# Window attention: scores and V on small TensorE tiles, tokens in patch order, low keys on VectorE

## What was changed

The host lays the tokens out in window order, rolled, so that two groups come in one contiguous transfer into a ring of two; the image buffers, the wrapped columns and the strided token copies of GpSimd go, and its token work is two instructions a group instead of four. The queries are spread by ScalarE alone, into 32 columns a window, and each window's scores are eight matmuls on 32x32 tiles of the array (four tiles, high and low keys). V is computed straight from the tokens on 128x32 tiles (four tiles, high and low weights, 16 moving columns), into two alternating banks; the replication goes. The low keys are subtracted by VectorE from PSUM instead of by GpSimd from a float32 copy, and that copy goes from ScalarE. The products with V stay as they are. The stages are listed in a new order, the low part of the output one step later, V one step earlier, and the attention has no loops: all steps are written out.

```diff
+        def load_tokens(eng, pair):
+            if pair >= RING:
+                eng.wait_ge(S["xs_lo"], 2 * (pair - RING) + 2)
+            b, at = pair * 2 // ABB, pair * 2 % ABB * AT
+            first = min(2, ABB - pair * 2 % ABB)
             for half in range(2):
-                eng.dma_start(img[C * half:C * half + C, slot, at * WD:(at + hi - lo) * WD],
-                              x[b, :, lo:hi, :].rearrange("c y x -> c (y x)")).then_inc(S[name], 16)
...
-        def place_queries(eng, g):
...
-            for h in range(SENT):
-                rows = slice(h * QROWS, (h + 1) * QROWS)
-                eng.dma_start(qx[g % 2][rows, :, h, :], q_s[rows, :].rearrange("p (w q) -> p w q", q=WIN))\
-                    .then_inc(S["qx_placed"], 16)
+                dst = xf[C * half:C * half + C, pair % RING, :]
+                eng.dma_start(dst[:, 0:first * AT], x[b, :, at:at + first * AT]).then_inc(S[f"x{pair % RING}"], 16)
...
# GpSimd
-                for ip in range(2):
-                    nc.gpsimd.tensor_copy(dst(0, ip), rows(0, ip)).then_inc(S["xs_ready"], 1)
-                pool.wait_ge(S["xs_ready"], g * 2 + 2)
-                for ip in range(2):
-                    nc.gpsimd.tensor_tensor(dst(C, ip), rows(C, ip), dst(C, ip), ALU.subtract).then_inc(S["xs_lo"], 1)
+                nc.gpsimd.tensor_copy(xs[u][:, :], src).then_inc(S["xs_hi"], 1)
+                pool.wait_ge(S["xs_hi"], g + 1)
+                nc.gpsimd.tensor_tensor(xs[u][C:P, :], src[C:P, :], xs[u][C:P, :], ALU.subtract).then_inc(S["xs_lo"], 1)
...
-            def k_low(g, u):
...
-                nc.gpsimd.tensor_tensor(k_l[:, :], k_f[u % 2], k_h[:, :], ALU.subtract).then_inc(S["k_lo"], 1)
...
-            attn_steps([(low_part, 5), (normalise, 4), (shift, 3), (k_low, 2), (take_tokens, 0)], None)
+            attn_steps([(low_part, 5), (normalise, 4), (shift, 3), (take_tokens, 0)], None)
# ScalarE
-                nc.scalar.activation(k_h[:, :], ps_k, ACT.Identity, bias=bias_k[:, :])
...
-                nc.scalar.activation(k_f[u % 2], ps_k, ACT.Identity, bias=bias_k[:, :]).then_inc(S["k_hi"], 1)
+                nc.scalar.activation(k_h[:, :], ps_k, ACT.Identity, bias=bias_k[:, :]).then_inc(S["k_hi"], 1)
...
-                for j in range(2):
-                    ins = nc.scalar.activation(qx[u % 2][rows, :, SENT + j, :], q3, ACT.Copy, scale=pair_m[rows, j:j + 1])
+                for a in range(2):
+                    ins = nc.scalar.activation(qx[u % 2][:, :, a, :], q3, ACT.Copy, scale=pair_m[:, a:a + 1])
...
-            attn_steps([(q_high, 2), (k_high, 2), (p_high, 5), (pair_high, 5), (v_high, 5), (spread, 2), (o_high, 6), (exp, 3)], act.Fori)
+            attn_steps([(q_high, 2), (p_high, 5), (pair_high(0), 5), (k_high, 2), (spread, 2), (v_high, 5), (pair_high(1), 5),
+                        (o_high, 6), (exp, 3)], None)
# VectorE
-            def replicate(g, u):
...
+            def k_low(g, u):
+                dve.wait_ge(S["k_hi"], g + 1)
+                nc.vector.scalar_tensor_tensor(k_l[:, :], ps_k, bias_k[:, :], k_h[:, :], ALU.add,
+                                               ALU.subtract).then_inc(S["k_lo"], 1)
...
-            attn_steps([(q_low, 2), (sums, 4), (reciprocals, 4), (replicate, 4), (scores, 3), (maxima, 3), (pair_low, 5),
-                        (turn, 4), (v_low, 5), (o_low, 6)], dve.Fori)
+            attn_steps([(sums, 4), (q_low, 2), (reciprocals, 4), (scores, 3), (maxima, 3), (k_low, 2), (o_low, 7), (v_low, 5),
+                        (turn, 4), (pair_low, 5)], None)
# TensorE
                 for n in range(NP):
-                    toks = xrep[:, n, :, :].rearrange("p a b -> p (a b)")
-                    nc.tensor.matmul(ps_v[:, n * C:n * C + C], toks, wv_h, start=True, stop=False)
-                    ins = nc.tensor.matmul(ps_v[:, n * C:n * C + C], toks, wv_l, start=False, stop=True)
+                    toks = xs[u][:, n * 2 * WIN:(n + 1) * 2 * WIN]
+                    for wv in (wv_h, wv_l):
+                        heads = wv.rearrange("p (a h e) -> p a h e", a=2, h=NH // 2)
+                        for hp in range(NH // 2):
+                            ins = nc.tensor.matmul(ps_v[u % 2][32 * hp:32 * hp + 32, n * 2 * HE:(n + 1) * 2 * HE], toks,
+                                                   heads[:, :, hp, :], start=wv is wv_h, stop=wv is wv_l,
+                                                   tile_position=(0, 32 * hp))
...
                 for w in range(NW):
-                    q = qx[u % 2][:, w, :, :].rearrange("p h q -> p (h q)")
                     cols = slice(w * WIN, (w + 1) * WIN)
-                    nc.tensor.matmul(ps_s[u % 2][:, cols], q, k_h[:, cols], start=True, stop=False)
-                    ins = nc.tensor.matmul(ps_s[u % 2][:, cols], q, k_l[:, cols], start=False, stop=True)
+                    for k in (k_h, k_l):
+                        for i in range(NH // 2):
+                            rows = slice(32 * i, 32 * i + 32)
+                            q = qx[u % 2][rows, w, :, :].rearrange("p a q -> p (a q)")
+                            ins = nc.tensor.matmul(ps_s[u % 2][rows, cols], q, k[rows, cols], start=k is k_h, stop=k is k_l,
+                                                   tile_position=(32 * i, 32 * i))
...
-            attn_steps([(qk, 2), (s, 3), (v, 5), (av, 6)], pe.Fori)
+            attn_steps([(qk, 2), (s, 3), (av, 6), (v, 4)], None)
```

More of the change, by code:

```diff
@@ L38 @@
 MASKED = -1e30
-IMG_SLOT = (HT + 3) * WD
+RING = 2
 TINY = float(np.finfo(np.float32).tiny)
@@ L79, in swin_linattn_moe @@
         one_rows = sb("one_rows", [P, P], F16)
-        img = sb("img", [P, 2, IMG_SLOT])
-        strip = sb("strip", [P, HT, 2])
+        stage = sb("stage", [P, HT * WD + E * HID + E * C])
+        xf = sb("xf", [P, RING, 2 * AT])
         xs = [sb(f"xs{i}", [P, AT], F16) for i in range(4)]
-        xrep = sb("xrep", [P, NP, 4, 2 * WIN], F16)
         k_h, k_l = sb("k_h", [P, AT], F16), sb("k_l", [P, AT], F16)
@@ L87, in swin_linattn_moe @@
         spread_buf = sb("spread_buf", [P, 4, NW * P], F16)
-        qx = [spread_buf[:, i, :].rearrange("p (w h q) -> p w h q", h=NH, q=WIN) for i in range(2)]
+        HW = NW * 2 * WIN
+        qx = [spread_buf[:, i, 0:HW].rearrange("p (w a q) -> p w a q", a=2, q=WIN) for i in range(2)]
         sc = [sb(f"sc{i}", [P, AT]) for i in range(2)]
@@ L93, in swin_linattn_moe @@
         px = [sb(f"px{i}", [P, 2, NP, 2, 2, WIN], F16) for i in range(2)]
+        vx = [spread_buf[:, 2 + i, :].rearrange("p (n a c) -> p n a c", a=2, c=P) for i in range(2)]
         def px_part(u, part, w):
@@ L101, in by_window @@
             return buf[:, :].rearrange("p (n q) -> p n q", q=WIN)
-        vx = [spread_buf[:, 2 + i, :].rearrange("p (n a c) -> p n a c", a=2, c=P) for i in range(2)]
         o_h = sb("o_h", [P, B * TOK], F16)
@@ L137, in swin_linattn_moe @@
         hl = [sb(f"hl{i}", [P, NM, T], F16) for i in range(2)]
-        k_f = [t[:, :, :].rearrange("p a b -> p (a b)").bitcast(F32)[:, 0:AT] for t in hh]
         ye = [sb(f"ye{i}", [P, NT, C]) for i in range(2)]
@@ L141, in swin_linattn_moe @@
         acc = [sb(f"acc{i}", [P, NT, C]) for i in range(2)]
-        flat = img[:, :, :].rearrange("p a b -> p (a b)")
+        flat = stage[:, :]
         FB1 = HT * WD
@@ L152, in bank @@
             return ps[:, 512 * i:512 * (i + n)]
-        ps_q, ps_k, ps_v = bank(0)[:, 0:AT], bank(1)[:, 0:AT], bank(2, 2)
+        ps_q, ps_k, ps_v = bank(0)[:, 0:AT], bank(1)[:, 0:AT], [bank(2), bank(3)]
         ps_s = [bank(4)[:, 0:AT], bank(5)[:, 0:AT]]
@@ L172, in y_src, with v_src @@
             return ps_ye[e % 2][0:w, 0:nt * C].rearrange("p (t c) -> p t c", c=C)
-        def v_src(hp):
-            return ps_v[32 * hp:32 * hp + 32, 0:NP * C].rearrange("p (n a h e) -> p n a h e", a=2, e=HE, h=NH // 2)[:, :, :, hp, :]
+        def v_src(u, hp):
+            return ps_v[u][32 * hp:32 * hp + 32, 0:NP * 2 * HE].rearrange("p (n a e) -> p n a e", a=2, e=HE)
         def v_diag(u, hp, lo):
@@ L189, in o_dst @@
             return buf[:, bass.ds(g * AT + ip * AT // 2, AT // 2)].rearrange("p (a j b) -> p j a b", a=WS, b=WS)
-        names = ("consts tables late zeroed img_top img0 img1 strip w_hi split xs_ready xs_lo xrep_ready k_hi k_lo q_hi q_lo qx_placed qx_act "
+        names = ("consts tables late zeroed x0 x1 w_hi split xs_hi xs_lo k_hi k_lo q_hi q_lo qx_ready "
                  "qk_done v_done s_done o_done v_hi v_lo sc_ready max_ready shift_ready exp_ready sum_ready rec_ready "
@@ L202, in swin_linattn_moe, with tokens_in @@
         block = ctx.enter_context(nc.Block())
[L204 to L208, removed]
-            for half in range(2):
-                eng.dma_start(img[C * half:C * half + C, slot, at * WD:(at + hi - lo) * WD],
-                              x[b, :, lo:hi, :].rearrange("c y x -> c (y x)")).then_inc(S[name], 16)
[L214 to L218, removed]
-        def place_queries(eng, g):
[L222 to L226, removed]
```

(147 more changed lines are left out.)

## The computation

```python
qkv = x.reshape(b, c, ht * wd).transpose(0, 2, 1) @ w1.T + b1
qkv = jnp.roll(qkv.reshape(b, ht, wd, c, 3), (-2, -2), axis=(1, 2))
# windows of 16 tokens, 8 heads of 8 channels
wei = jnp.einsum('bhijpe,bhijqe->bhijpq', Q, K) / jnp.sqrt(8.0)
wei = wei + pos_emb[rel[..., 0], rel[..., 1]]       # and row_mask, col_mask at the last windows
attn = jax.nn.softmax(wei, axis=-1)
out = jnp.einsum('bhijpq,bhijqe->bhijpe', attn, V)
h = out @ w2.T + b2
# behind it: layernorm, linear attention, layernorm, 8 experts with the best 2 weighted
```

## The kernel as it stood

| quantity | value |
|---|---|
| median of 3 runs (lowest to highest) | 745.57 us (744.74 to 745.72) |
| the profiled execution's own time | 746.47 us |
| its span | 744.6 us |
| busy over the span | VectorE 88%, TensorE 77%, GpSimd 75%, ScalarE 73% |
| 190 to 230 us (attention): busy of 40 us | VectorE 38.5, ScalarE 36.3, GpSimd 29.8, TensorE 28.7 |
| 400 to 744 us (experts): busy of 344 us | VectorE 326.8, TensorE 320.5, GpSimd 299.8, ScalarE 272.8 |
| granted TensorE clock, 190 to 230 us | 0.71 of full speed |

### Its profile

How to read it: one execution, slowest core, us unless ns; L and a number is a source line. 1 busy time by engine, 2 the same in 40 slices (tenths; PEclk the granted TensorE clock), 3 DMA queues, 4 the chain that set the end, 5 groups by cost and what they waited for, 6 DMA issues and landing times.

```text
span 744.6 us, 30030 instructions
## 1 busy us (share of the span) xinstructions
PE 576.6 (77%) x10894; PEld 434.5 (58%) x10894; DVE 657.9 (88%) x1843; ACT 541.9 (73%) x1200; POOL 558.5 (75%) x778
## 2 busy tenths in 40 slices
PE   2367576577676557755699999999999999999995
PEld 0256465466565556644366666666666666666664
DVE  4379799799999879984799999999999999999994
ACT  2378799789998664440488878887888788877884
POOL 7476678678776336663488888888888888888887
PEclk9987667766767655555799999999999999999998
DMA  7513312511111400000000000000000000000000
GB/s 176 100 13 57 57 12 22 88 9 12 11 10 16 130 2 0 0 1 1 1 9 11 9 14 7 7 7 14 7 7 7 10 11 7 7 7 14 9 9 13
DMA packets 93483, 16.87 MB, mean 23 GB/s; under 512 B 91961, under 2 KB 91962, under 8 KB 92730
## 3 DMA queue, kind: packets, MB, share of 16 engines
q1 hardware_dynamic: 93434, 16.21, 12.7%
HBM read 10.58 MB, written 3.21 MB: 19 GB/s over the span
## 4 chain that ended last, share of the span: by engine, by line
DVE 28%; issue 20%; POOL 19%; PE 11%; ACT 8%; SPq 8%; DMA 4%; POOLq 1%; DVEq 1%; ACTq 0%
SPq L229 7%; POOL yc L518 7%; DVE hl L896 6%; POOL acc L524 6%; DVE ln_n L327 5%; DMA spread_buf<-q_s 4%; ACT hh L653 3%; DVE spread_buf L710 2%; DVE smax L303 2%; ACT ye L661 2%; POOL pt_l L479 2%; DVE px L749 2%; DVE h L768 1%; ACT xa L642 1%; PE ps L940 1%
## 5 line engine op out<-in xcount | busy, mean ns | idle before, releaser
L896 DVE SCALAR_TENSOR_TENSOR hl<-ps,hh 128x512 f16<-128x512 f32 (+1 forms) x400 | 259.5, 669 | 6.1 <-ACT hh L653 2.7
L653 ACT ACTIVATE hh<-ps 128x512 f16<-128x512 f32 (+1 forms) x400 | 233.0, 587 | 37.6 <-PE ps L1082 37.1
L1097 PE MATMUL ps<-f_h,hh 128*128 128x64 f16 x1600 | 181.9, 193 | 17.7 <-DVE hl L896 17.7
L1097 PEld LDWEIGHTS ps<-f_h,hh 128*128 128x128 f16 x1600 | 147.4, 98 | 75.6 <-DVE hl L896 38.2
L1099 PE MATMUL ps<-f_h,hl 128*128 128x64 f16 x1600 | 182.0, 193 | 0.0
L1098 PE MATMUL ps<-f_l,hh 128*128 128x64 f16 x1600 | 182.0, 193 | 0.0
L1098 PEld LDWEIGHTS ps<-f_l,hh 128*128 128x128 f16 x1600 | 143.9, 98 | 19.8
L518 POOL TENSOR_TENSOR yc<-ye,comb 128x256 f32<-128x256 f32 (+1 forms) x200 | 130.1, 651 | 29.1 <-ACT ye L661 11.3
L1081 PE MATMUL ps<-xa,w_h 128*128 128x512 f16 (+1 forms) x400 | 151.2, 378 | 0.0
L1082 PE MATMUL ps<-xb,w_l 128*128 128x512 f16 (+1 forms) x400 | 150.6, 377 | 0.0
L1099 PEld LDWEIGHTS ps<-f_h,hl 128*128 128x128 f16 x1600 | 144.2, 98 | 0.0
(11 more groups left out here) (149 smaller groups left out, 1569.1 us busy)
## 6 DMA issues: line engine op xcount, KB each, us to landing
img<-in_x SPq DMA_DIRECT2D x8, 784.0 KB, 8.8
out_dram<-acc SPq DMA_DIRECT2D x24, 128.0 KB, 2.0
spread_buf<-q_s SPq DMA_DIRECT2D x168, 14.0 KB, 2.2
img<-in_f SPq DMA_DIRECT2D x1, 1024.0 KB, 5.4
img<-in_f SPq DMA_DIRECT2D x1, 512.0 KB, 6.7
img<-in_fb SPq DMA_DIRECT2D x1, 512.0 KB, 8.4
img<-in_x SPq DMA_DIRECT2D x2, 252.0 KB, 3.9
late_consts<-in_late SPq DMA_DIRECT2D x1, 356.0 KB
```

What stands on the lines that cost most here:

```text
L653: nc.scalar.activation(hh[e % 2][:, m, 0:n], z_src(e, m, n), ACT.Relu).then_inc(S["h_hi"], 1)
L896: nc.vector.scalar_tensor_tensor(hl[e % 2][:, m, 0:n], z_src(e, m, n), 0.0, hh[e % 2][:, m, 0:n], ALU.max, ALU.subtract).then_inc(S["h_lo" ...
L1097: nc.tensor.matmul(dst, hi, f2_h[:, f * NM + m, :], start=False, stop=False, skip_group_check=True)
```

## Forecast, written ahead of the run

VectorE was taken to set the pace in attention, at 7.2 us a step instead of 7.89: about 15 us saved, plus 10 us in filling the pipeline, 25 us less, giving 720 us (695 to 775), with the expert stage untouched.

## Timing with the edit

The edit cost 11.8% of the run time.

The changed kernel takes 833.64 us (median of 4, 832.65 to 837.52) against 745.64 us: 1.1184 times as long, 95% interval 1.1139 to 1.123. It is slower by 88 us, although VectorE, ScalarE and GpSimd all have less to do.

The account below looks back on a forecast made before the run.

Parts of the forecast that it names:

- the sum: Window-attention stage: about 15 us from steady steps and 10 us from filling the pipeline, 25 us less, 720 us.
- The prediction's rival: TensorE in attention: 336 small tile products a step at 25 ns, 9.9 us with others, near 795 us; slower given 0.28.
- the old 25 ns spacing: TensorE's scores before the change: matmuls 25 ns apart; kept by the tile products, they would take 8.4 us a step.
- the 15 ns that the forecast needed: TensorE's small tile products in attention: tiles must overlap and come at 15 ns or less; no row showed that yet.
- VectorE's gain: VectorE's attention steps: 7.2 us instead of 7.89, 0.7 us over some 22 steady steps, about 15 us.
- half of 1.2 us: VectorE's low-probability products: 1.77 us beside busy GpSimd, 0.57 us with it idle; about half the difference expected back.
- The quicker start: Filling of the attention pipeline: queries no longer travel by DMA, whose one wait of VectorE was 8.03 us; 10 us saved.

## Looking back

### Why the prediction was wrong

The prediction was 720 us, 695 to 775, with a chance of 0.68 on faster: VectorE would go on setting the pace, at 7.2 us a step instead of 7.89, and the start would be 10 us quicker. The kernel took 833.64 us against 745.64 us.

**The main cause: TensorE waits for its instructions.** The change quadruples the matmuls of the scores and of V and removes the loop at once. A step of the attention then holds 792 instructions that are each run once, and they arrive in blocks of 256 (16 KB) at one block in 3.8 us. 3.09 blocks make the 11.7 us that a step takes, where a steady step took 7.9 us. The trace shows it directly: 128 matmuls in 1.17 us, then 2.30 us of nothing, and stops like this one every 256 instructions from 20 to 335 us. Leaving out 112 of a step's 396 matmuls (the products with the low keys, 1 us of array time) took 3.3 us from each step and brought the kernel to 739.2 us. Putting TensorE's steps into a loop of two, with one more token copy, gave 777.7 us; that same kernel written out took 836.9 us. Writing out alone does not do it: the old kernel, with 144 matmuls a step instead of 396, took 749.8 us when its TensorE steps were written out.

**The step that failed: the sum had no term for the removed loops.** The prediction kept VectorE as the engine that sets the pace, and weighed TensorE by the spacing of matmuls on the array only; the arrival of TensorE's instructions, 3.8 us a block and 11.7 us a step, set the pace in its place. The diff said in plain sight that the loop argument became `None` while the matmuls per step rose from 144 to 396; the page before had an instruction queue of 0.51 MB. That multiplication (28 steps of 792 instructions of 64 bytes, 1.4 MB) was not made. What a block costs, no row quoted ahead of the prediction gives; the removed loops could have stood as a rival with a chance of its own.

**The prediction's rival named the right engine for the wrong reason.** It had TensorE slow the kernel to 795 us if every tile product kept the old 25 ns spacing. They came 9 ns apart, better than the 15 ns that the forecast needed; that the kernel got slower by TensorE all the same was luck for this rival. The Trainium skill (TensorEngine Tiling (Array Packing), Key Properties) says that different tiles can load weights and multiply in parallel. The 9 ns agree, but no run separates that from each product being smaller. Nor does the granted clock carry the loss: at 2.4 GHz (1.00, score steps at 26.86 and, 14 steps later, 190.22 us) a step took 11.7 us, and at 1.2 GHz (0.50, 200.69 and, 11 steps later, 334.70 us) 12.2 us. Two executions of the change with a mean granted clock of 0.997 and 0.846 took 832.77 and 832.65 us.

**VectorE's gain was real, but hidden.** The forecast was 7.2 us a step, since the two products for the low probabilities, 1.77 us beside a busy GpSimd, would get back half of 1.2 us. With TensorE's steps in a loop of two and GpSimd's token copies first in its step, while instructions were at hand, VectorE ran steps of 6.44 us back to back, against 7.89 before. The two products fell from 1.77 to 0.54 us, so they got back all of the 1.2 us. In the change itself the gain only lengthens a wait: VectorE is 22 us busy of 40 and waits 3 to 4 us in most steps for the scores.

**The quicker start came, and was not the point.** The first score step came 3 us earlier, and the second 7.0 us behind it instead of 11.3, now that the queries no longer go by DMA: 7 us of the 10 that were counted. From the third on the steps were already 10 to 12 us apart.

**What stays open.** Whether the change with a full supply would beat 745 us was not shown: the best looped execution took 753.5 us, with its first and last steps still written out and instructions of the loop fetched again in mid-run, which cost three steps 18 us. Without these 18 us it would come to about 735 us, an estimate from that one trace. Why they were fetched again is not known, and three more executions of the same kernel took 769 to 810 us.

### What to carry to other kernels

When a diff unrolls a loop or cuts matmuls into smaller ones, count instructions per step: here 256 of TensorE's cost 3.8 us to bring in, so as an estimate a step of TensorE code without a loop takes at least its instructions divided by 256, times 3.8 us. Read the instruction queue's bytes in the page, and look for "issue" gaps at equal counts of instructions in the chain of waits. Small tiles multiply the instructions: here the change's gain showed (steps of 6.44 us) only while the instructions stayed in a loop of 102 KB, and a loop that was too large (204 KB) was worse than none.

### What the runs showed of the hardware

- TensorE code without a loop was supplied at one 16 KB block in 3.75 to 3.8 us in two kernels with 3.09 and 2.22 blocks a step. The Trainium skill (Runtime: NRT & Kernel Launch, Instruction fetch mechanics) calls the cost of a block boundary mostly hidden; here one boundary showed 2.30 us in the open, and the measurement decides.
- Loop bodies of 74 KB and of 102 KB ran for long stretches without a fetch, one of 204 KB never did; yet the one of 102 KB was once fetched again in mid-loop (9 packets between 165 and 215 us). The Trainium skill (Runtime: NRT & Kernel Launch, Instruction fetch mechanics) gives 128 KiB for TensorE's instructions; the three sizes agree, the second fetch is not explained by it.
- Two float16 products of 128x448 on VectorE took 1.77 us together while GpSimd worked on operands of its own, and 0.54 us mostly in a gap of GpSimd.
